# Partner tile scaled one unit later and the scan's first loads as steps of their own, in a two-layer convolution and scan kernel

## The chip, the cores and the metric

The kernel runs on the 8 NeuronCores of one Trainium2 chip, each core on one image of the batch, with no exchange between them. The time is that of the slowest core, in microseconds on the device (us). A profile shows the slowest core of one execution. TensorE is PE (PEld its weight loads), VectorE is DVE, ScalarE is ACT, GpSimd is POOL; SP is the SyncE queue that issues every DMA of this kernel.

## What is computed

The input is 8 images of 64 x 64 pixels with 192 channels. Two layers follow each other. Layer 0 is a projection, a depthwise 3 x 3 convolution, a state-space scan in two directions and an MLP; the change does not touch it. Layer 1 splits the channels in halves. The left half goes through two 3 x 3 convolutions and a 1 x 1 one. The right half is normalised, projected to 192 channels xi and 192 gate channels z, and then:

```
xi = silu(conv(xi, conv2d_w, conv2d_b, groups=D_INNER))
xs4 = concat([x2, flip(x2, -1)], 1)      # 4 directions: rows, columns, both backwards
x_dbl = einsum('bkdl,kcd->bkcl', xs4, x_proj_w)      # 6 steps, 16 B, 16 C
delta = softplus(einsum('bkrl,kdr->bkdl', dts, dt_proj_w) + dt_proj_b)
h = exp(d_t[..., None] * A) * h + (d_t * u_t)[..., None] * b_t[:, :, None, :]
y = einsum('bkdn,bkn->bkd', h, c_t);   ys = ys + Ds * xs4
```

The four directions are added, normalised, gated with silu(z), projected, interleaved with the left half, and the input is added.

## The kernel before, in words

**An order written by hand.** `order()` returns one list of steps (name, index, part). Every engine walks the same list and runs what it has for each step, so the list sets the order of the instructions on each engine and of the DMAs on SP. Between engines there are semaphores only: a wait stands on the waiting engine, in order, and what follows it there waits too.

**The names of the steps.** a and b are layer 0, c its gate and MLP, d the left half of layer 1, e the normalisation, in-projection and depthwise convolution of its right half, f the preparation of the scan, s the scan, g and h the end. `e.inproj(i, 0..3)` projects strip i (512 of 4096 pixels). `e.conv(i, 0..8)` convolves strip i: for strips 4 to 7 PE does five taps for each channel half (96 channels), VectorE the other four and the sum; ScalarE applies silu to strips in pairs, (4, 5) and (6, 7), and SP stores each pair.

**Preparing the scan.** f works in blocks p = 0 to 15: p // 8 is the axis, p % 8 gives the column tile of 1024 pixels and the half of the channels (96). A block serves two directions, forward and backward. `f.project(p, 0..1)` (even p) makes the steps, B and C of 1024 pixels; `f.steps(p, 0..3)` projects the steps, two parts for each direction, and ScalarE takes relu and abs; `f.soft(p, 0..3)` is exp for each direction, then ln, with an addition on POOL and the store of the steps (`dld`); `f.drive(p, 0..1)` multiplies with the input on POOL; `f.rest(p, 0..5)` splits the product in three bf16 parts with PE and ScalarE and stores them (`ptd`), three parts for each direction.

**The scan.** It has 384 units in the order of the list UNITS: direction 0, 1, 3, 2; four column tiles c; six groups d of 32 channels; four groups g, of 16 channels by 8 states = 128 rows and 1024 pixels. `s(u, 0..2)` is a slot. A unit takes a decay on ScalarE (exp of the steps, `s_decay`), an expansion of the driving term by PE into PU, a product with B on VectorE, the scan instruction on VectorE (L1759), a product with C on POOL (L1917), and a sum over states on PE into PY, three slots later (LAG). Four units make a tile v of the output, copied by ScalarE to YS and stored by SP. For units 160 to 379 every fourth product with B is POOL's. The first half of direction 0's channels in a column tile (units 0 to 11) comes from block 0, the second half (12 to 23) from block 1.

The loads: the steps (`fetch_de`, DE <- dld, two units each, three buffers), the driving terms (`fetch_pt`, PTS <- ptd, three DMAs for four units, two buffers), B and C (`fetch_bc`, BRS <- bcd, four DMAs of 512 KB for 24 units, two buffers), and the partner tile (`fetch_partner`, one buffer PA). A partner is what is added to a tile before its sum: for direction 0 the convolved input, which ScalarE has first to scale by Ds (the lines at L1433), for directions 3 and 2 the stored outputs of the directions before. `fetch_partner(v + 1)` is issued in slot 4v + 3 and waits until the first sum of tile v has used PA; PE takes the scaled tile in slot 4v + 3 of tile v.

**Where the stages share memory.** The buffers of stage e lie in the same memory as the scan's rings: its padded image YE and what follows in SC (the steps, decays, states and outputs of the scan), its weights and gate buffers in BRS (B and C) and one gate buffer in PTS. That is why SP waits in `s(0, 0)` for the end of stage e (`X.take_over(sp, "e")`) before it issues the first loads of the scan.

**The order around the start of the scan.** The list `chain[0]` holds all of block 0, both directions, with f.steps and f.soft of block 1 put in; it is merged evenly into the last steps of c and e, so all of it stands ahead of `s(0, 0)`. The rest of block 1 is spread over slots 0 to 4, the following blocks over slots 0 to 16, 16 to 68 and 68 to 160.

Of the kernel before, what the change touches and what calls it, by code (L numbers as in the profile page):

```python
# [83 lines left out]
LAG = 3  # L84
# [20 lines left out]
TURN, JOIN = True, False  # L105


def parts(name, i):


    if name in ("a.load", "a.side", "b.fetch", "b.store", "c.load", "g.load", "h.load", "h.rest"):
        return [TURN]
    return {
        "a.begin": [TURN], "a.turn": [TURN, JOIN], "a.project": [TURN] * 3,
        "a.conv": [TURN] * NTAP + [JOIN],
        "a.silu": [TURN, JOIN], "a.tokens": [TURN] * 4 if i % 3 == 2 else [],
        "b.setup": [TURN] * 8, "b.prepare": [TURN] * 2, "b.mix": [TURN], "b.out": [TURN] * 2,
        "c.begin": [TURN], "c.gate": [TURN] * 6 + [JOIN], "c.outp": [TURN] * 2,
        "c.mlp": [TURN] * 6, "c.mlp2": [TURN] * 4 + [JOIN],
        "d.begin": [TURN], "d.in": [TURN], "d.load": [TURN],  # L120
        "d.conv1": [TURN] * 9 + [JOIN], "d.conv2": [TURN] * 9 + [JOIN], "d.conv3": [TURN, JOIN],
        "e.begin": [TURN] * 2, "e.ln": [TURN] * 5, "e.inproj": [TURN] * 4, "e.conv": [TURN] * 9, "e.image": [TURN],
        "f.begin": [TURN], "f.project": [TURN] * 2 if i % 2 == 0 else [],
        "f.steps": [TURN] * 4, "f.soft": [TURN] * 4, "f.drive": [TURN] * 2, "f.rest": [TURN] * 6,
        "g.mean": [TURN] * 4, "g.var": [TURN] * 3,
        "h.gates": [TURN] * 3, "h.base": [TURN] * 4, "h.final": [TURN] * 5,
    }[name]

# [70 lines left out]
def order():  # L199


    def merged(x, y):
        at = [((n + 0.5) / len(x), 0, n) for n in range(len(x))] + [((n + 0.5) / len(y), 1, n) for n in range(len(y))]
        return [(x, y)[w][n] for _, w, n in sorted(at)]

    mlp, drive = listed(Order.gate_and_mlp), listed(Order.steps_and_drive)
    chain = [[step for name in ("f.project", "f.steps", "f.soft", "f.drive", "f.rest") for step in drive
              if step[:2] == (name, i)] for i in range(2)]
    drive = [step for step in drive if step[1] > 1]

    at = mlp.index(("c.gate", 0, 0))
    mlp = [step for step in mlp if step[:2] != ("c.gate", 0)]
    mlp[at:at] = [("c.gate", 0, p) for p in (0, 2, 4, 1, 3, 5, 6)]
    for n, step in enumerate((("e.begin", 0, 0), ("e.begin", 0, 1))):
        mlp.insert(mlp.index(("c.gate", 0, 6)) + 1 + n, step)

    for i, used in enumerate((("c.outp", 7, 1), ("c.mlp", 7, 5))):
        mlp.insert(max(mlp.index(used), mlp.index(("e.conv", 2 * i + 1, 8))) + 1, ("e.image", i, 0))
    mlp_end = max(mlp.index(("c.mlp2", 7, 4)), mlp.index(("e.image", 1, 0))) + 1

    rows, conv = listed(Order.projection), listed(Order.convolution)
    ahead = rows.index(("a.project", 2, 2)) + 1
    pace = len(conv) / 8 * 5 / (len(rows) - ahead)
    at = [((n, 1), step) for n, step in enumerate(conv)] + [((n * pace, 0), step) for n, step in enumerate(rows[ahead:])]
    first = rows[:ahead] + [step for _, step in sorted(at)]
    first += listed(Order.layer0) + mlp[:mlp_end] + [("f.begin", 0, 0)]
    soon, half = drive.index(("f.rest", 2, 5)) + 1, drive.index(("f.rest", 7, 5)) + 1

    follow = [[(name, 1, q) for q in range(4)] for name in ("f.steps", "f.soft")]
    chain[0][12:12], chain[0][10:10] = follow[1], follow[0]  # L230
    chain[1] = [step for step in chain[1] if step not in follow[0] + follow[1]]
    streams = [(chain[1], 0, 4), (drive[:soon], 0, 16), (drive[soon:half], 16, 68), (drive[half:], 68, 160),
               (listed(Order.left_half), 176, 310)]
    at = [((u + p / 3, 0, 0), ("s", u, p)) for u in range(NU + LAG + 1) for p in range(3)]
    for w, (steps, begin, end) in enumerate(streams):
        at += [((begin + (end - begin) * n / len(steps), 1 + w, n), step) for n, step in enumerate(steps)]
    for i in range(8):
        done = NU - 96 + 24 * (i // 2 + 1) + LAG + 3
        for n, (after, name, p) in enumerate(LAST):
            if i >= 6 and name in ("h.load", "h.rest"):  # L240
                after = -8.6 + 0.4 * (name == "h.rest")
            if i >= 6 and name == "h.base":
                after = -6 + 0.6 * p if i == 6 else -6.4 + p / 10
            at.append(((done + after + 3 * (i % 2), 5 + i, n), (name, i, p)))
    first += merged(mlp[mlp_end:], chain[0])
    return first + [step for _, step in sorted(at)]


# [213 lines left out]
class Tiles:  # L462


    def __init__(self, nc, A, ctx):
# [131 lines left out]


        sc, br = Memory(SC, (ND + NA + NH + NHC) * 1024), Memory(self.BRS, NBR * 4 * 1024)
        self.YE = sc(2 * PADN, 96).rearrange("p (j y x) -> p j y x", j=2, y=PADW)  # L600
        self.XN = [sc(512, 96) for _ in range(2)]
        self.SQ1, self.RS1 = sc(512, 96), sc(512, 96)
# [505 lines left out]
def scalar_steps(K, X):  # L1108
# [296 lines left out]
    def s_slot(u, p):  # L1405
        if p == 0:
            if u == 0:
                s_decay(0)
        if p == 1 and u + 1 < NU and not by_pool(u + 1):
            s_decay(u + 1)  # L1410
        if p == 1 and 2 <= u < NU + 2:
            w = u - 2
            k, c, d, g = UNITS[w]
            gi, e = d * 4 + g, 1023 if k < 2 else 0
            ac.wait_ge(S["s_scan"], w + 1)
            act(K.CR[:, gi:gi + 1], K.H[:, w % NH, e:e + 1], ACT.Copy).then_inc(S["s_last"], 1)
        if p == 1 and by_pool(u + 1):
            s_decay(u + 1)
        if p == 1 and by_pool(u + 2):
            w = u + 2  # L1420
            ac.wait_ge(S["s_mulC"], w - NH + 1)
            ac.wait_ge(S["s_last"], w - NH + 1)
            for q in range(2):
                ac.wait_ge(*X.at("pe_bank", 2 * BY_POOL[w] + q + 1, "s"))
                act(K.H[:, w % NH, strip(q)], X.bank(("s", u, q))[:, :], ACT.Copy).then_inc(S["act_copy"], 1)
        if p == 2:
            if LAG <= u < NU + LAG and (u - LAG) % 4 == 3:
                w, v = u - LAG, (u - LAG) // 4
                ac.wait_ge(S["s_sum"], w + 1)
                if v >= 2:  # L1430
                    ac.wait_ge(S[f"ys{v % 2}"], 16 * (v // 2))
                act(K.YS[:, v % 2, :], K.PY, ACT.Copy).then_inc(S["s_y"], 1)
            if u % 4 == 1 and u // 4 < 24:  # L1433
                v = u // 4
                ac.wait_ge(S["pa"], 16 * (v + 1))
                d = UNITS[4 * v][2]
                act(K.PA[:, :], K.PA[:, :], ACT.Copy, scale=K.DV0[:, 15 + d:16 + d]).then_inc(S["s_pa"], 1)
# [93 lines left out]
def vector_steps(K, X):  # L1531
# [207 lines left out]
    def s_slot(u, p):  # L1739
        if p == 0 and 1 <= u <= NU:  # L1740
# [2 lines left out]
            gi = d * 4 + g  # L1743
            first = c == (0 if k < 2 else 3)
            h, a, x = K.H[:, w % NH, :], K.decays(w), K.PU[:, w % 2, :]
            if by_pool(w):
                x = h
                v.wait_ge(*X.at("po_mul", BY_POOL[w] + 1, "s"))
# [201 lines left out]
def sync_steps(K, X):  # L1950
# [268 lines left out]
    def fetch_partner(v):  # L2219
# [2 lines left out]
        if n:  # L2222
            sp.wait_ge(S["s_sum"], 4 * PARTNERS[n - 1] + 1)
        if k == 0:
            sp.wait_ge(*X.at("xco", 32 * e_silus(7)))
            src = K.xcd[d // 3, 32 * (d % 3):32 * (d % 3) + 32, c * 1024:(c + 1) * 1024].rearrange("r (q n) -> q r n", q=4)
        else:
            summed(UNITS.index((k - 2, c, d, 0)) // 4 + 1)
            src = K.yd[k - 2, d, c]
# [13 lines left out]
        sp.wait_ge(S["ys0"], 16 * ((n + 1) // 2))  # L2243
        sp.wait_ge(S["ys1"], 16 * (n // 2))

    def s_slot(u, p):
        if u == 0 and p == 0:
            X.take_over(sp, "e")
            fetch_bc(0)
            for n in range(NPT):  # L2250
                fetch_pt(n)
            for n in range(ND):
                fetch_de(n)
            fetch_partner(0)
        if p == 1 and u and u % 2 == 0 and u // 2 + ND - 1 < NU // 2:
            fetch_de(u // 2 + ND - 1)
        if p == 2:
            if u % 4 == 2 and NPT <= (u + 6) // 4 < NU // 4:
                fetch_pt((u + 6) // 4)
            if u % 4 == LAG % 4 and 4 < u < NU + LAG:  # L2260
                put((u - LAG) // 4 - 1)
            if u % 24 == LAG and u // 24 + 1 < NU // 24:
                fetch_bc(u // 24 + 1)
            if u % 4 == LAG % 4 and 0 <= (u - LAG) // 4 - COLUMNS < 6:
# [35 lines left out]
    def h_final(i, p):  # L2300
        if p == 4:
# [3 lines left out]
    do = {"a.begin": a_begin, "a.load": a_load, "a.turn": a_turn, "a.silu": a_silu, "a.tokens": a_tokens, "b.setup": b_setup,  # L2305
          "b.fetch": b_fetch, "b.store": b_store, "c.begin": c_begin, "c.load": c_load, "c.mlp2": c_mlp2,
          "d.begin": d_begin, "d.load": d_load, "d.conv3": d_conv3, "e.begin": e_begin, "e.conv": e_conv, "e.image": e_image,
          "e.inproj": e_inproj, "f.project": f_project, "f.soft": f_soft, "f.rest": f_rest, "s": s_slot,
          "g.load": g_load, "h.load": h_load, "h.rest": h_rest, "h.final": h_final}
    return do  # L2310

# [131 lines left out]
```

## Time and profile before

| | us |
|---|---|
| median of 3 runs (lowest to highest) | 2365.18 (2361.31 to 2373.58) |
| the profiled execution, its own time | 2357.39 |
| its span, from the first instruction to the last (core 2) | 2355.6 |
| spans of the 8 cores | 2328.7 to 2355.6 |
| busy: PE / DVE / ACT / POOL | 1806.1 / 1712.0 / 1236.6 / 1456.0 |

The busy times are sums over stages that have different bounds, so a stretch is read by itself: layer 0 with its MLP runs to about 830 us, stage e and the preparation to about 890, the scan from about 910 to 2200, the end after that. Times within the trace are counted from the first instruction. In a timeline a row is start, duration, engine, line, operation, output <- inputs, and in brackets the idle time of the engine before it with what ended it.

### The profile page before, as it was taken

Reading aid. Unit: us, or ns where it says so; the run is one execution under the profiler, and the core shown is the slowest. Engines: PE = TensorE matmul, PEld = TensorE weight load, DVE = VectorE, ACT = ScalarE, POOL = GpSimd, SP = SyncE. Lnnn points to the kernel's source line nnn. Section 1 sums busy time; section 2 is a strip of 40 time slices with the busy share of each in tenths; the row PEclk is TensorE's granted clock in tenths of the full one; section 3 lists DMA queues with packets and bytes.
Section 4 is the critical chain, followed back from the end, with each engine's and each line's share of the span. In section 5 each row is a group of like instructions: output and inputs, shape, how many; then the busy total and the mean of one; then the engine's idle time right before and its main releaser. Section 6 shows DMA issues by size and latency. Waiting matters only on the chain. (4 is left out here: it accounts for less than half of the span.)

```text
span 2355.6 us, 29786 instructions; the slowest of 8 cores (2328.7 to 2355.6 us)
## 1 busy us (share of the span) xinstructions
PE 1806.1 (77%) x9684; PEld 815.4 (35%) x9778; DVE 1712.0 (73%) x1467; ACT 1236.6 (52%) x2228; POOL 1456.0 (62%) x782
## 2 busy tenths in 40 slices
PE   6995999879999795677675766655888878767767
PEld 3554888733334232222221211111222222223425
DVE  2683666432224374789897999899999999989994
ACT  3554555421535465777666665555545554544552
POOL 1123777520010031989786888788889888878883
PEclk9997999989999897888897887777889898878878
DMA  3333444541321136666656656657665568477553
GB/s 96 122 125 107 126 126 126 150 147 56 97 77 34 54 88 145 181 166 180 163 138 168 170 151 166 164 147 158 155 152 132 143 168 183 125 186 176 140 150 92
DMA packets 172736, 319.79 MB, mean 136 GB/s; under 512 B 32124, under 2 KB 89704, under 8 KB 172584
## 3 DMA queue, kind: packets, MB, share of 16 engines
q1 hardware_dynamic: 172584, 317.88, 51.5%
q8 instruction: 81, 1.33, 0.3%
q14 instruction: 71, 0.58, 0.1%
HBM read 226.31 MB, written 91.49 MB: 135 GB/s over the span
## 5 line engine op out<-in xcount | busy, mean ns | idle before, releaser
L1917 POOL TENSOR_TENSOR SC<-SC,BRS 128x1024 f32<-128x1024 f32 x384 | 900.7, 2358 | 216.1 <-DVE SC L1759 105.6
L1759 DVE TENSOR_TENSOR_SCAN SC<-SC,CR,PU 128x1024 f32<-128x1024 f32 x245 | 575.0, 2347 | 74.7 <-ACT SC L1112 44.0
L709 PE MATMUL PU<-PTS,SELB 128*128 128x512 bf16 x594 | 215.9, 440 | 358.2 <-DVE SC L1759 324.2
L1112 ACT ACTIVATE SC<-SC,A 128x1024 f32<-128x1024 f32 x329 | 375.1, 1141 | 136.0 <-DMA SC<-dld 135.7
L1535 DVE TENSOR_TENSOR PU<-PU,BRS 128x1024 f32<-128x1024 f32 x329 | 397.9, 1209 | 38.0 <-PE PU L709 37.8
L709 PE MATMUL PY<-SC,CB 128*32 128x256 f32 x3072 | 282.0, 449 | 2.0 <-ACT YS L1112 1.6
L709 PEld LDWEIGHTS PU<-PTS,SELB 128*128 128x128 bf16 x658 | 52.6, 103 | 541.3 <-issue 534.3
L709 PE MATMUL PU<-RA,RB 128*128 128x64 f32 (+3 forms) x774 | 219.4, 430 | 19.1 <-DVE RA L1535 14.2
L1759 DVE TENSOR_TENSOR_SCAN SC<-SC,PU 128x1024 f32<-128x1024 f32 x84 | 192.1, 2287 | 31.2 <-ACT SC L1112 21.7
L709 PE MATMUL PB<-RA,PX 96*128 96x512 f32 x288 | 169.6, 679 | 2.5 <-issue 1.9
L1848 POOL TENSOR_TENSOR RB<-RA,RB 128x768 f32<-128x768 f32 x64 | 116.0, 1813 | 82.1 <-issue 65.2
L1112 ACT ACTIVATE RA<-PB 96x512 bf16<-96x512 f32 (+4 forms) x241 | 109.9, 465 | 88.7 <-PE PB L709 60.3
L709 PEld LDWEIGHTS PU<-RA,RB 128*128 128x128 f32 (+2 forms) x774 | 116.2, 194 | 106.3 <-issue 89.6
L709 PEld LDWEIGHTS PY<-SC,CB 128*32 128x32 f32 x3072 | 70.7, 118 | 222.6 <-issue 174.2
L1923 POOL TENSOR_TENSOR SC<-SC,BRS 128x1024 f32<-128x1024 f32 x55 | 129.6, 2356 | 12.2 <-ACT SC L1112 11.8
L1112 ACT ACTIVATE SC<-PB 128x512 f32<-128x512 f32 x110 | 61.4, 595 | 134.7 <-remote 71.7
L1870 POOL TENSOR_TENSOR RA<-RA 128x1536 f32<-128x1536 f32 x8 | 27.4, 3419 | 164.9 <-DMA RA<-y0d 164.8
L1538 DVE SCALAR_TENSOR_TENSOR T<-RA,V,T 128x512 f32<-128x512 f32 x96 | 82.7, 861 | 54.7 <-POOL T L1809 52.2
L709 PE MATMUL PB<-RA,RB 128*128 128x64 f32 (+2 forms) x478 | 108.8, 374 | 1.8 <-issue 1.8
L1809 POOL TENSOR_TENSOR T<-T,PX 128x512 f32<-128x512 f32 x24 | 33.2, 1387 | 123.8 <-ACT PX L1112 123.8
L1112 ACT ACTIVATE RA<-PU 128x384 f32<-128x384 f32 (+2 forms) x194 | 74.6, 385 | 65.1 <-DVE PU L1535 44.4
L1759 DVE TENSOR_TENSOR_SCAN SC<-PU,CR,SC 128x1024 f32<-128x1024 f32 x43 | 100.1, 2328 | 6.7 <-ACT PU L1112 3.9
(301 smaller groups left out, 3053.4 us busy)
## 6 DMA issues: line engine op xcount, KB each, us to landing
SC<-dld SPq DMA_DIRECT2D x192, 512.0 KB, 5.6
BRS<-bcd SPq DMA_DIRECT2D x64, 512.0 KB, 10.2
PTS<-ptd SPq DMA_DIRECT2D x288, 64.0 KB, 4.2
ptd<-RA SPq DMA_DIRECT2D x22, 576.0 KB, 4.2
RA<-y0d SPq DMA_DIRECT2D x16, 768.0 KB, 6.2
yd<-YS SPq DMA_DIRECT2D x96, 128.0 KB, 3.7
tkd<-RB SPq DMA_DIRECT2D x32, 262.0 KB, 2.9
RA<-tkd SPq DMA_DIRECT2D x32, 262.0 KB, 3.2
```

The source lines that it names most:

```text
L709: return nc.tensor.matmul(out, w, x, start=start, stop=stop, skip_group_check=True)
L1112: return ac.activation(out, in_, f, **kw)
L1535: return v.tensor_tensor(out, a, b, op)
L1538: return v.scalar_tensor_tensor(out, a, s, b, op0, op1)
L1759: v.tensor_tensor_scan(h, a, x, 0.0 if first else K.CR[:, gi:gi + 1], MUL, ADD).then_inc(S["s_scan"], 1)
L1809: po.tensor_tensor(o, o, o8, ADD).then_inc(S["side"], 1)
L1848: po.tensor_tensor(K.MM[u % 2].rearrange("p (h t) -> p h t", h=6), K.EE[u % 2].rearrange("p (h t) -> p h t", h=6), K.GS[u % 2].unsqueeze(1 ...
L1870: po.tensor_tensor(K.Y0, K.Y0, K.Y1, ADD).then_inc(S["c_ysum"], 1)
L1917: po.tensor_tensor(K.HC[:, w % NHC, :], K.H[:, w % NH, :], K.BR[:, (w // 24) % NBR, 1, w % 2, :], MUL).then_inc(S["s_mulC"], 1)
L1923: po.tensor_tensor(K.H[:, w % NH, :], K.H[:, w % NH, :], K.BR[:, (w // 24) % NBR, 0, w % 2, :], MUL).then_inc(S["po_mul"], 1)
```

## The change

The three loads at the start of the scan become steps of their own, `s.first(0, 0..2)`, put into the list after e.conv(5, 8), e.conv(6, 4) and e.conv(7, 3); each waits on SP for what it overwrites. Stage e's buffers in BRS start 4096 columns later, in the half that holds the second set of B and C. Ahead of the scan the list holds only `opening`: of block 0 direction 0 alone. `second`, with the rest of block 0 and all of block 1 but no projection, is spread over slots 0 to 5.5; the following blocks up to f.rest(2, 5) start at slot 2 instead of 0. ScalarE waits for the whole convolution before its first decay, VectorE for the in-projection before its first scan, and SP's wait for all of stage e moves to slot 3. The partner tile of direction 0 is scaled in slot 4v + 2 instead of 4v + 1, behind the copy of the tile before, and its fetch waits for the strips it reads instead of all.

```diff
@@ order
-    chain = [[step for name in ("f.project", "f.steps", "f.soft", "f.drive", "f.rest") for step in drive
-              if step[:2] == (name, i)] for i in range(2)]
+    opening = [("f.project", 0, 0), ("f.project", 0, 1), ("f.steps", 0, 0), ("f.steps", 0, 1), ("f.soft", 0, 0),
+               ("f.soft", 0, 2)] + [("f.drive", 0, 0), ("f.rest", 0, 0), ("f.rest", 0, 1), ("f.rest", 0, 2)]
+    second = [step for step in drive if step[1] == 0 and step not in opening]
+    second = [step for name in ("f.steps", "f.soft", "f.drive") for step in second if step[0] == name] + \
+        [("f.steps", 1, q) for q in range(4)] + [("f.soft", 1, q) for q in range(4)] + \
+        [step for step in second if step[0] == "f.rest"] + \
+        [step for name in ("f.drive", "f.rest") for step in drive if step[:2] == (name, 1)]
...
-    follow = [[(name, 1, q) for q in range(4)] for name in ("f.steps", "f.soft")]
-    chain[0][12:12], chain[0][10:10] = follow[1], follow[0]
-    chain[1] = [step for step in chain[1] if step not in follow[0] + follow[1]]
-    streams = [(chain[1], 0, 4), (drive[:soon], 0, 16), (drive[soon:half], 16, 68), (drive[half:], 68, 160),
+    streams = [(second, 0, 5.5), (drive[:soon], 2, 16), (drive[soon:half], 16, 68), (drive[half:], 68, 160),
...
-    first += merged(mlp[mlp_end:], chain[0])
+    late = mlp[mlp_end:]
+    some = late.index(("e.conv", 6, 0))
+    late = merged(late[:some], opening) + late[some:]
+    for n, used in enumerate((("e.conv", 5, 8), ("e.conv", 6, 4), ("e.conv", 7, 3))):
+        late.insert(late.index(used) + 1, ("s.first", 0, n))
+    first += late
@@ Tiles.__init__
         sc, br = Memory(SC, (ND + NA + NH + NHC) * 1024), Memory(self.BRS, NBR * 4 * 1024)
+        br(4 * 1024)
@@ scalar_steps, s_slot
             if u == 0:
+                ac.wait_ge(*X.at("half", 16, "e"))
                 s_decay(0)
...
-            if u % 4 == 1 and u // 4 < 24:
+            if u % 4 == 2 and u // 4 < 24:
@@ vector_steps, s_slot
+            if w == 0:
+                v.wait_ge(*X.at("e_p", 32))
@@ sync_steps, fetch_partner
-            sp.wait_ge(*X.at("xco", 32 * e_silus(7)))
+            sp.wait_ge(*X.at("xco", 32 * e_silus(2 * c + 1)))
@@ sync_steps
-    def s_slot(u, p):
-        if u == 0 and p == 0:
-            X.take_over(sp, "e")
+    def s_first(_, p):
+
+        if p == 0:
             fetch_bc(0)
+        if p == 1:
+            sp.wait_ge(*X.at("half", 12, "e"))
+            for n in range(ND):
+                fetch_de(n)
+        if p == 2:
+            sp.wait_ge(*X.at("zo1", 64))
             for n in range(NPT):
                 fetch_pt(n)
-            for n in range(ND):
-                fetch_de(n)
             fetch_partner(0)
+
+    def s_slot(u, p):
...
+            if u == LAG:
+                X.take_over(sp, "e")
             if u % 24 == LAG and u // 24 + 1 < NU // 24:
                 fetch_bc(u // 24 + 1)
```

## Rows read from the trace of the kernel before

**Rows 1.** Stretches: us, busy us (instructions) of each engine, granted clock, DMA share, GB/s.

```profile
833.00:887.00 54.00, 51.52 (x118) 19.62 (x118) 39.08 (x36) 38.18 (x52) 21.03 (x8) 0.97 0.30 88
887.00:911.00 24.00, 2.32 (x5) 1.29 (x7) 1.23 (x1) 4.47 (x3) 0.00 (x0) 0.53 0.91 204
911.00:997.00 86.00, 65.77 (x249) 23.54 (x251) 58.55 (x35) 69.88 (x113) 61.52 (x27) 0.85 0.59 157
997.00:1270.00 273.00, 187.31 (x868) 56.46 (x876) 236.94 (x137) 184.20 (x311) 219.92 (x94) 0.86 0.63 166
1270.00:1770.00 500.00, 331.07 (x1660) 96.69 (x1691) 469.63 (x272) 288.15 (x493) 422.54 (x180) 0.80 0.63 157
```

The engines in a row of the stretches are PE, PEld, DVE, ACT, POOL, in this order.

**Rows 2.** Timeline of VectorE, end of the convolution and first product and scan.

```profile
852.85 8.24 DVE L1538 SCALAR_TENSOR_TENSOR RB<-SC,V,RB 96x512 f32<-96x512 f32 x3
...
862.30 2.31 DVE L1538 SCALAR_TENSOR_TENSOR RB<-SC,V,RB 96x512 f32<-96x512 f32 x3
...
886.19 0.68 DVE L1535 TENSOR_TENSOR RB<-RB,PU 96x512 f32<-96x512 f32 x1
909.35 1.23 DVE L1535 TENSOR_TENSOR PU<-PU,BRS 128x1024 f32<-128x1024 f32 x1 [22.48 <-PE PU L709]
912.48 2.29 DVE L1759 TENSOR_TENSOR_SCAN SC<-SC,PU 128x1024 f32<-128x1024 f32 x1 [1.89 <-ACT SC L1112]
```

**Rows 3.** Timeline of SP, the first loads of the scan.

```profile
891.32 4.30 SPq L1960 DMA_DIRECT2D BRS<-bcd  x4
895.66 7.20 SPq L1960 DMA_DIRECT2D PTS<-ptd  x6
902.91 1.80 SPq L1960 DMA_DIRECT2D SC<-dld  x3
```

**Rows 4.** Timeline of ScalarE, last silu, table load, first decay, two activations of 512.

```profile
888.30 1.91 ACT L1112 ACTIVATE RB<-RB 96x2048 f32<-96x2048 f32 x1
890.23 1.28 ACT L1335 ACT_TABLE_LOAD   x1
911.30 1.15 ACT L1112 ACTIVATE SC<-SC,A 128x1024 f32<-128x1024 f32 x1 [19.79 <-DMA SC<-dld]
...
918.30 1.26 ACT L1112 ACTIVATE XT<-PB,V 96x512 f32<-96x512 f32 x2
```

**Rows 5.** Waits of ScalarE from 911 to 997: us, times, longest us.

```profile
ACT PA L1112 <- DMA PA<-xcd: 7.5, 1, 7.5
```

**Rows 6.** Timeline of VectorE, the four long stalls from 997 to 1270.

```profile
1052.68 2.35 DVE L1759 TENSOR_TENSOR_SCAN SC<-SC,CR,PU 128x1024 f32<-128x1024 f32 x1 [3.52 <-ACT SC L1112]
...
1145.48 2.35 DVE L1759 TENSOR_TENSOR_SCAN SC<-SC,CR,PU 128x1024 f32<-128x1024 f32 x1 [5.44 <-ACT SC L1112]
...
1163.72 2.35 DVE L1759 TENSOR_TENSOR_SCAN SC<-SC,CR,PU 128x1024 f32<-128x1024 f32 x1 [3.04 <-ACT SC L1112]
...
1247.36 2.35 DVE L1759 TENSOR_TENSOR_SCAN SC<-SC,CR,PU 128x1024 f32<-128x1024 f32 x1 [11.10 <-ACT SC L1112]
```

**Rows 7.** Timeline of ScalarE, one scaling of a partner tile.

```profile
1244.64 0.51 ACT L1112 ACTIVATE PA<-PA,DV 128x256 f32<-128x256 f32 x1 [14.54 <-DMA PA<-xcd]
```

**Rows 8.** Timeline of PE ahead of the scan.

```profile
833.25 1.38 PE L709 MATMUL PU<-SC,BRS 96*96 96x512 f32 x2 [4.02 <-ACT SC L1112]
...
851.31 1.02 PE L709 MATMUL PB<-XI,RA 128*128 128x512 f32 x2
...
879.51 4.45 PE L709 MATMUL PU<-SC,BRS 96*96 96x512 f32 x10
```

**Rows 9.** Timeline of POOL, an addition of f.soft in the scan.

```profile
941.44 2.37 POOL L1895 TENSOR_TENSOR XT<-XT 96x1024 f32<-96x1024 f32 x1 [2.25 <-ACT XT L1112]
```

**Rows 10.** Timeline of SP, the partner tile's load behind four of B and C.

```profile
1226.51 4.07 SPq L1960 DMA_DIRECT2D BRS<-bcd  x4
1230.68 0.74 SPq L1960 DMA_DIRECT2D PA<-xcd  x1
```

**Rows 11.** The page's DMA issues: KB each, median us from issue to landing.

```profile
BRS<-bcd SPq DMA_DIRECT2D x64, 512.0 KB, 10.2
```

More of the change, by code:

```diff
@@ L125, in parts @@
         "g.mean": [TURN] * 4, "g.var": [TURN] * 3,
+        "s.first": [TURN] * 3,
         "h.gates": [TURN] * 3, "h.base": [TURN] * 4, "h.final": [TURN] * 5,
@@ L2307, in sync_steps @@
           "d.begin": d_begin, "d.load": d_load, "d.conv3": d_conv3, "e.begin": e_begin, "e.conv": e_conv, "e.image": e_image,
-          "e.inproj": e_inproj, "f.project": f_project, "f.soft": f_soft, "f.rest": f_rest, "s": s_slot,
+          "e.inproj": e_inproj, "f.project": f_project, "f.soft": f_soft, "f.rest": f_rest, "s.first": s_first, "s": s_slot,
           "g.load": g_load, "h.load": h_load, "h.rest": h_rest, "h.final": h_final}
```

## The prediction

> **What bounds the kernel now.** I read the spans first, then stretches of the span by engine, then the timelines of the engines around the start of layer 1's scan, then what VectorE and ScalarE wait for. In the long middle of the scan VectorE is the bound: 469.6 of 500 us busy from 1270 to 1770 [rows 1]. A unit of the scan is one product (1.23 us) and one scan instruction (2.29 us early, with nothing carried) [rows 2], 3.56 us from start to start when nothing is late. What is lost lies before: VectorE is busy 58.6 of 86 us from 911 to 997, 236.9 of 273 from 997 to 1270, and from 887 to 911 it does next to nothing [rows 1].
>
> The hole from 887 to 911 has one cause. The depthwise convolution ends at 886.19 + 0.68 = 886.87 and the next VectorE instruction starts at 909.35, after 22.48 us of idle; the first scan instruction starts at 912.48 [rows 2]. In between SP issues the scan's first loads one behind the other, the four of B and C from 891.32, the six of the driving terms to 902.86, then the three of the steps to 904.71 [rows 3]; ScalarE's first decay waits 19.79 us for such a load and starts at 911.30 [rows 4]. Nobody computes; all wait for loads that are issued only when the whole convolution is stored.
>
> From 911 to 997 (35 VectorE instructions, 17.5 units) ScalarE is the bound: 69.9 of 86 us busy [rows 1], in order, with 7.5 us more of idle in one wait for a partner tile [rows 5]. From 997 to 1270 four VectorE stalls, 3.52, 5.44, 3.04 and 11.10 us, all released by a decay of ScalarE, make 23.1 us [rows 6]; the last stands right behind 14.54 us in which ScalarE waits for a partner tile [rows 7].
>
> **Part 1: the convolution ends earlier.** Ahead of the scan the change keeps one half of block 0 (direction 0, one half of the channels). It moves into the scan f.steps(0,2), (0,3), f.steps(1,0..3), f.soft(0,1), (0,3), f.soft(1,0..3), f.rest(0,3..5) and f.drive(0,1), with three step stores and one driving-term store on SP. PE is nearly full ahead of the scan, 51.5 of 54 us [rows 1]. It loses six projections of two instructions at 1.02 (6.1 us) and, for f.rest, two more such pairs (2.0; a few shorter ones I leave out): 8.1 us. A wait of 4.02 us before e.inproj(6,1) [rows 8] goes too, because ScalarE now empties e.inproj(6,0) before it copies f.project(0,0). VectorE loses contention: three taps take 2.31 us alone and 8.24 beside POOL's additions and products [rows 2], and of the eight such POOL operations that run there now two stay. PE's last taps start at 879.51 and take 4.45, so they end at 883.96 [rows 8]; less 8.1 and 4.0 that is 871.9, and VectorE's end follows by 0.7 to 2.9. I take 874 for the end of the convolution, 13 us earlier. Lower bound of this gain: the PE wait stays and part of the 8.1 turns into waits for f.rest(0,0), 6 us. Upper bound 15.
>
> **Part 2: the first loads overlap the convolution.** The buffers of the convolution stage move to the upper half of BRS, so the lower half can be loaded while it runs. The loads of B and C stand behind the store of strips 4 and 5, then the three step loads, then the six driving terms and the partner tile. With the convolution as in part 1 strips 4 and 5 are done near 857 (four halves of 4.4 us before 874) and stored near 860, so the loads are issued from 860 to 874, at the prices of [rows 3]: 4.3, 1.8, 7.2. The first tile's terms are issued by 870 and, landing as now some 9 us after their third issue (near 899.3 now, product at 909.35), permit the product at 878 to 879. ScalarE, after the convolution, has silu 1.91, a table load 1.28 and the first decay 1.15 [rows 4], perhaps a table load ahead of silu: 878.4 to 879.7. First scan at 879.5 instead of 912.48: **33 us earlier**, 13 of them from part 1. Bounds: 22 if the loads land 11 us later than this, 36 if all is tight.
>
> The added waits: ScalarE's for the whole convolution stands behind a silu that waits for it anyway; VectorE's for the in-projection ends some 20 us before; SP's for strips 0 to 5 comes after it waited for their silu; SP's for the last gate store meets one that goes out before the silu of strips 4 and 5, as it stands in the order. Behind each the whole scan is queued on that engine, but each is met when reached: zero. Were one not, the loads would slip by it, which the lower bound above holds. The large wait moved to slot 3 on SP has B and C of the next column tile and the partner tile behind it; all it names is done by then. Zero.
>
> **Part 3: the moved work comes back in the scan.** On ScalarE 16 activations of 512 columns at 0.63 (1.26 for two) and 7 of 1024 at the 1.15 of a decay [rows 4] make 18.1 us. The stretch holds 69.9 busy, 7.5 of partner wait and 8.6 of other waits. In the new order the partner scaling comes after more work and one unit later, so the 7.5 go. 69.9 + 18.1 = 88.0 without any wait, 96.6 if the 8.6 stay, against 86 now. I take 94, since the other waits are for PE, which is given 8.1 us more work as well: **8 us back**. Ends: 2 (all waits vanish) and 20 (unit loads late behind the four added SP stores, as in rival 1). POOL gets six operations of 2.37 [rows 9] (the two of f.drive(1) run ahead of the scan now, as POOL has nothing to wait for in its first slot) on 61.5 of 86 [rows 1]: 75.7, below ScalarE, so it costs nothing while it does not fall three tiles of the output ring behind.
>
> **Part 4: the scaling one unit later.** At slot 4v+1 ScalarE has made decays up to unit 4v+2 when it stops for the tile; at 4v+2 it has made one more, so VectorE gets one more unit of 3.56 us before it starves. PE needs the scaled tile at slot 4v+3, which is unchanged and still later. Of the four stalls that gives 3.52 + 3.56 + 3.04 + 3.56 = **13.7 us**. Ends: 5 (the tile's fetch slips along with the rest) and 23.1 (all vanish). Why not all: the tile is issued at 1230.68 behind four loads of 512 KB and ScalarE is released at 1244.64 [rows 7, 10], 14 us later, and one such load alone takes 10.2 us to land [rows 11].
>
> The Trainium skill, DMA: Bandwidth & Descriptors, section Anatomy of one DMA, fits a transfer as 2.0 us plus bytes over 436e3 per us (on another issuing path). By that, an estimate, one 512 KB load would take 3.2 us and four with the partner tile 7.1; the row has 14, so the measurement decides here. By that fit all four stalls would go, and the sum would be some 9 us larger.
>
> **Sum.** 33 - 8 + 13.7 = 38.7 us less. VectorE bounds the rest, so it carries to the end. The profiled execution took 2357.4 (span 2355.6); it lies 7.8 below the median of the runs shown, 2365.2. From its own time: 2318.7; at the median's level 2326.5, rounded to **2326**.
>
> **Rivals.** (1) *The start of the scan pays more.* SP is in order, and the added stores wait for ScalarE and POOL ahead of the loads for units 6 to 15. A step load issued by 904.71 lets a decay start at 911.30 [rows 3, 4], 6.6 us later. If two or three pairs of units wait that long, part 3 costs 20 to 25 and not 8: 2338 to 2343. For it: ScalarE saturated, SP in order. Against it: loads are issued some units ahead. Chance 0.14. (2) *The loads do not get ahead.* SP comes to them only when the convolution is nearly over, because ScalarE's silu of strips 4 and 5 is late: of the 33 only 13 and a few us stay, 18 in all with parts 3 and 4: 2347. Against it: that silu waits for nothing after VectorE's strips. Chance 0.06. (3) *All partner stalls vanish*, because the tile is fetched earlier too: the copy of the finished outputs now stands ahead of the scaling on ScalarE, and the fetch behind that copy's store on SP. Then part 4 is 23.1 and the sum 48: 2317. Chance 0.12. The fit of the Trainium skill's page DMA: Bandwidth & Descriptors points the same way. (4) *Slower: the scaling becomes PE's last arrival.* PE's partner product waits for the scaling two units (7.1 us) later than ScalarE may make it, three (10.7) before. Where ScalarE lags VectorE by more than 7.1 us, PE stops before the next unit's expansion. It decides against the change once it takes 46.7 / 24 = 1.9 us from each of the 24 tiles, a lag of 9 us all along; at 2.5 us it gives 2379. Against it: ScalarE is busy 184 of 273 us after 997 [rows 1]. Chance 0.04. (5) *No difference.* Part 1 gives 13, the loads only 10 of their 20, part 3 takes its 20 and part 4 gives its 5: a gain of 8, 2357. Chance 0.04.
>
> **How the numbers follow.** Forecast 0.60, rivals as given. The forecast's own ends, one term at a time at its end: 2317 to 2338. The range leaves out the slower case, the no-change case, half of rival 2 and the far ends: 2308 to 2347. A change of under 0.5% (11.8 us) can hardly be told from none. Faster 0.90 (all but the two last rivals, less 0.02 for the worse half of rival 2), same 0.06, slower 0.04.
>
> **What would show it.** Right: VectorE's idle stretch before the first product falls from 22.5 to under 8 us; first scan near 880; B and C loads issued before the convolution's last VectorE instruction; unit 17 some 94 us after the first scan; ScalarE's long waits for partner tiles become shorter by a unit and stay only behind the groups of four loads. Wrong: first scan after 890, ScalarE waiting for step loads among the first 16 units, or PE waiting for the scaling.

## The result, and the profile after

The changed kernel takes 2348.6 us (median of 6 runs) beside 2371.2 for the kernel before: ratio 0.990, 95% interval 0.986 to 0.994, some 24 us less. Timed again beside the experiments it gave 0.995 (0.991 to 0.999). The profiled execution took 2342.6, with a span of 2340.8 on core 2, again the slowest core. The forecast was 2326, in a range of 2308 to 2347: the direction holds, the time lies 1.6 us above that range, and the gain is a little over half of the 39 us summed up. Executions in which one die (cores 0 to 3, or 4 to 7) ran at a lower clock are left out of the ratios, not of the medians; the profile of e2 below is one, and its cores 0 to 3, the undisturbed die, are read.

The convolution of the kernel before as one stretch of core 2 (columns as in [rows 1]):

```profile
827.80:886.90 59.10, 52.94 (x122) 19.98 (x120) 43.04 (x43) 40.31 (x55) 21.03 (x8) 0.97 0.30 88
```

And stretches of core 2 after the change, the convolution, the hole behind it and the first units, then a piece out of the convolution:

```profile
829.10:882.50 53.40, 48.47 (x102) 18.08 (x102) 31.59 (x43) 24.77 (x32) 5.32 (x2) 0.90 0.44 106
882.50:897.00 14.50, 2.52 (x6) 1.10 (x7) 1.32 (x3) 5.62 (x4) 0.00 (x0) 0.64 0.92 231
897.00:991.00 94.00, 74.27 (x255) 27.25 (x253) 57.26 (x33) 83.05 (x131) 70.01 (x31) 0.86 0.53 143
...
852.00:859.50 7.50, 7.16 (x10) 2.63 (x11) 6.19 (x9) 3.67 (x6) 0.28 (x1) 0.54 0.00 1
```

The convolution is 5.7 us shorter. The hole behind it has shrunk from 24 us [rows 1] to 14.5, and in it the DMA engines are busy 0.92 of the time: the loads are now early, but not yet there. Behind it ScalarE is busy 83 of 94 us. The timeline of VectorE shows the hole itself, where [rows 2] had 22.48 us of idle, and two more behind it:

```profile
881.83 0.68 DVE L1545 TENSOR_TENSOR RB<-RB,PU 96x512 f32<-96x512 f32 x1 [0.80 <-PE PU L718]
895.59 1.23 DVE L1545 TENSOR_TENSOR PU<-PU,BRS 128x1024 f32<-128x1024 f32 x1 [13.08 <-PE PU L718]
896.93 2.29 DVE L1771 TENSOR_TENSOR_SCAN SC<-SC,PU 128x1024 f32<-128x1024 f32 x1
...
914.86 1.23 DVE L1545 TENSOR_TENSOR PU<-PU,BRS 128x1024 f32<-128x1024 f32 x1 [6.13 <-PE PU L718]
...
927.69 1.23 DVE L1545 TENSOR_TENSOR PU<-PU,BRS 128x1024 f32<-128x1024 f32 x1 [9.21 <-PE PU L718]
```

SP's timeline, to be set against [rows 3]:

```profile
867.09 0.79 SPq L1972 DMA_DIRECT2D xcd<-RB  x2
867.97 5.35 SPq L1972 DMA_DIRECT2D BRS<-bcd  x4
873.42 4.82 SPq L1972 DMA_DIRECT2D SC<-dld  x3
878.34 7.69 SPq L1972 DMA_DIRECT2D PTS<-ptd  x6
```

And PE's, the first product of f.rest(0,0) and the first expansion:

```profile
852.34 2.02 PE L718 MATMUL PB<-RA,CB 96*96 96x512 f32 x2 [2.20 <-POOL RA L1918]
854.15 0.63 PE L718 MATMUL PB<-RA,MINUS 96*96 96x512 bf16 x1
854.58 3.62 PE L718 MATMUL PU<-SC,BRS 96*96 96x512 f32 x4
...
859.88 4.46 PE L718 MATMUL PU<-SC,BRS 96*96 96x512 f32 x10
...
894.48 1.86 PE L718 MATMUL PU<-PTS,SELB 128*128 128x512 bf16 x4 [12.76 <-DMA PTS<-ptd]
```

B and C are issued from 868, ahead of the convolution's end as forecast, but 8 us later than forecast; the driving terms stand behind the seven loads of 512 KB of B, C and steps, are issued from 878 and let PE go at 894.5. The issue table for 866 to 897 says the same: from issue to landing 11.8, 16.2 and 11.5 us.

```profile
BRS<-bcd SPq DMA_DIRECT2D x4, 512.0 KB, 11.8
...
SC<-dld SPq DMA_DIRECT2D x3, 512.0 KB, 16.2
PTS<-ptd SPq DMA_DIRECT2D x6, 64.0 KB, 11.5
```

In the scan three long stalls stay on core 2, one unit later than in [rows 6] (1053.50 is unit 32, the others 56 and 80), and the one of 3.04 us is gone:

```profile
1053.50 2.35 DVE L1771 TENSOR_TENSOR_SCAN SC<-SC,CR,PU 128x1024 f32<-128x1024 f32 x1 [4.89 <-ACT SC L1121]
1147.06 2.35 DVE L1771 TENSOR_TENSOR_SCAN SC<-SC,CR,PU 128x1024 f32<-128x1024 f32 x1 [6.88 <-ACT SC L1121]
1244.97 2.35 DVE L1771 TENSOR_TENSOR_SCAN SC<-SC,CR,PU 128x1024 f32<-128x1024 f32 x1 [10.33 <-ACT SC L1121]
```

Core 2 alone misleads there. Its VectorE waits for ScalarE's decays between 1000 and 1330 for 24.7 us, where it had 26.5; core 5 has 11.8, where it had 25.7 (core 5 after):

```profile
DVE SC L1771 <- ACT SC L1121: 11.8, 6, 6.3
```

Between units 17 and 96 core 2 gained 2 us, the other seven 7 to 17. So below times are medians over the 8 cores, from the trace of each run: from the first VectorE instruction of e.conv(4,0) to the end of the convolution (conv) and to the start of the scan instruction of unit n (u0 and so on), with the ratio to the kernel before on the same chip. The kernels that begin with e are those of the next section.

```
                   conv   u0    u3    u6    u17   u48   u96   u200  u383   ratio (95%)
before             59.2   83.7  98.7 115.0 166.1 287.0 478.8 846.4 1479.6
after              53.4   67.3  85.0 113.6 160.9 278.2 462.4 827.6 1464.6  0.990 (0.986-0.994)
e7_changed_again   53.4   65.6  84.1 112.9 159.7 277.3 460.0 827.2 1459.7  0.995 (0.991-0.999)
e1_scale_early     53.4   65.9  84.3 112.8 165.8 283.8 477.4 843.9 1481.2  0.998 (0.996-1.001)
e12_scale_alone    59.2   84.0  99.0 114.6 164.3 278.6 461.3 825.3 1456.4  0.990 (0.987-0.994)
e4_loads_alone     59.2   72.8  89.1 104.7 157.8 272.7 456.6 824.5 1458.9  0.991 (0.987-0.995)
e5_moved_alone     53.4   80.5  98.4 127.0 174.1 289.9 472.6 837.9 1469.5  0.999 (0.996-1.001)
e3_terms_first     53.4   63.4  77.3 106.1 153.2 270.6 458.3 825.2 1453.7  0.990 (0.987-0.993)
e8_own_wait        53.4   59.2  74.2 103.0 149.6 268.3 453.8 820.3 1452.8  0.987 (0.983-0.991)
e10_spread         53.4   59.2  73.8  94.5 150.4 268.3 453.6 820.0 1452.9  0.987 (0.983-0.991)
e11_rest_later     52.3   61.1  80.3 109.1 154.9 273.7 457.6 823.7 1462.5  0.989 (0.986-0.992)
e9_own_old_work    59.2   65.1  81.2  97.4 146.7 260.7 441.1 806.3 1440.8  0.983 (0.980-0.987)
```

The first scan starts 16.4 us earlier and not 33; 11.2 of it are gone by unit 17; and between units 17 and 96 another 11.2 come in. What is left at unit 96, 16.4 us, and at the last unit, 15 to 20, lies between what the two ratios give (24 and 12 us).

### The profile page after: what moved, and what is told of

It is laid out like the page before. It is cut to its first block and busy times, and to the rows that moved or that the text cites. A ratio compares the mean times of both kernels' runs of the same rounds, so it can differ in the third digit from the quotient of the medians.

```text
span 2340.8 us, 29883 instructions; the slowest of 8 cores (2314.7 to 2340.8 us)
## 1 busy us (share of the span) xinstructions
PE 1815.7 (78%) x9778; PEld 813.6 (35%) x9778; DVE 1699.1 (73%) x1467; ACT 1238.0 (53%) x2228; POOL 1455.4 (62%) x782
## 5 line engine op out<-in xcount | busy, mean ns | idle before, releaser
L1771 DVE TENSOR_TENSOR_SCAN SC<-SC,CR,PU 128x1024 f32<-128x1024 f32 x245 | 574.9, 2347 | 71.0 <-ACT SC L1121 39.1
L718 PE MATMUL PU<-PTS,SELB 128*128 128x512 bf16 x658 | 231.0, 438 | 342.1 <-DVE SC L1771 328.9
L718 PE MATMUL PU<-RA,RB 128*128 128x64 f32 (+3 forms) x774 | 214.4, 424 | 16.7 <-DVE RA L1545 14.0
L1771 DVE TENSOR_TENSOR_SCAN SC<-SC,PU 128x1024 f32<-128x1024 f32 x84 | 192.1, 2287 | 31.9 <-ACT SC L1121 22.8
L1121 ACT ACTIVATE PU<-SC,A 128x1024 f32<-128x1024 f32 x55 | 61.3, 1115 | 79.9 <-DVE SC L1771 79.7
```

Of the source, the lines that this page charges most:

```text
L718: return nc.tensor.matmul(out, w, x, start=start, stop=stop, skip_group_check=True)
L1121: return ac.activation(out, in_, f, **kw)
L1771: v.tensor_tensor_scan(h, a, x, 0.0 if first else K.CR[:, gi:gi + 1], MUL, ADD).then_inc(S["s_scan"], 1)
```

## The experiments

**The scaling of the partner tile.** Undone in the changed kernel (e1), and done alone in the kernel before (e12):

```diff
-            if u % 4 == 2 and u // 4 < 24:
+            if u % 4 == 1 and u // 4 < 24:
```

> The changed kernel with the scaling of the partner tile back in slot 4v + 1; all else as changed. Theory A (drain: a partner tile behind the four loads of B and C lands when the DMA engines have moved what is queued ahead of it, so it does not matter which slot waits for it): within 4 us of the changed kernel, 0.988 to 0.993 of the kernel before, VectorE's long stalls at units 31, 55 and 79 instead of 32, 56 and 80 and of 3 to 11 us as before. Theory B (the prediction's: one unit of cover for each of four stalls): 13.7 us slower than the changed kernel, 0.996 of the kernel before, and stalls 3.5 us longer each than in the changed kernel.

> The kernel before with the scaling of the partner tile one unit later and nothing else. If part 4 of the prediction holds by itself, it gives 13.7 us (5 to 23): a ratio of 0.994 (0.990 to 0.998), gained between units 17 and 96, with the first scan where it was (84). Rival: the scaling later is worth something only with the other parts; ratio 0.998 to 1.002.

e1: 0.998, so without the scaling the rest of the change is worth nothing that can be measured. e12: 0.990, as much as the whole change, and the largest gain that was expected of it. Most of the gain stands where the prediction put it: from unit 17 to 96 e12 needs 297.0 us, the kernel before 312.7, and the first scan is where it was; where the other 7.5 of its 23.2 us at the last unit come from, before unit 17 and behind unit 96, was not looked into. ScalarE's waits for partner tiles from 905 to 1310, on the slowest core of e12 (54.6 us in 11 waits, longest 14.5, in the kernel before):

```profile
ACT PA L1112 <- DMA PA<-xcd: 25.1, 7, 10.8
```

**The partner tile's place in the queue.** Its fetch ahead of the four loads of B and C instead of behind them (e2):

```diff
-            if u % 24 == LAG and u // 24 + 1 < NU // 24:
-                fetch_bc(u // 24 + 1)
             if u % 4 == LAG % 4 and 0 <= (u - LAG) // 4 - COLUMNS < 6:
                 fetch_columns((u - LAG) // 4 - COLUMNS)
             if u % 4 == 3 and (u + 1) // 4 in PARTNERS:
                 fetch_partner((u + 1) // 4)
+            if u % 24 == LAG and u // 24 + 1 < NU // 24:
+                fetch_bc(u // 24 + 1)
```

> The changed kernel with the partner tile's load issued ahead of the four loads of B and C in its slot instead of behind them. Theory A (drain): the tile lands within 6 us of its issue, ScalarE's waits of 6.8, 8.5 and 13.9 us for it fall below 2, and VectorE gains 10 to 20 us by unit 96: 0.982 to 0.986 of the kernel before. Rival (what starves VectorE there is every load behind the four, the steps too): the stalls stay 4 to 10 us long, and the decays ahead of them wait for step loads instead of standing behind the scaling: 0.989 to 0.992.

0.9995 (0.997 to 1.002): the gain is lost, which neither theory had. Up to unit 96 it is not: from unit 17 to 96 e2 needs 296 to 302 us on cores 0 to 3, where the changed kernel has 299 to 310. There ScalarE hardly waits for the partner tile now, but more for the steps, which stand behind the same four loads; its waits for loads from 890 to 1310, e2 on core 2 (the changed kernel has 36.1 us for the partner tile there, longest 13.9, and 9.5 for the steps):

```profile
ACT SC L1121 <- DMA SC<-dld: 21.0, 11, 6.5
...
ACT PA L1121 <- DMA PA<-xcd: 7.6, 4, 3.2
```

So in these units the four loads hold up what stands behind them, the steps in place of the tile. The loss comes later, in units 192 to 288 (direction 3, whose partners are stored outputs): e2 needs 325 to 331 us on cores 0 to 3, the changed kernel 315 to 317. The swap has also put the four loads behind SP's wait for the partner tile: at unit 195 they are issued 14.6 us after the start of unit 192's scan, 8.5 in the changed kernel, and VectorE's waits for decays in that stretch are 13.8 us and not 3.0 (core 2). That this wait is the cause fits, but was not tested by itself.

**The order of the first loads.** B, driving terms, two step loads, C, third step load, partner tile (e3); and then a semaphore for B alone (`of_b`), so that the first product does not wait for C, for which POOL alone waits (e8):

```diff
@@ s_first on SP, all of it at p == 0
+            fetch_bc(0, (0,))
+            sp.wait_ge(*X.at("zo1", 64))
+            for n in range(NPT):
+                fetch_pt(n)
+            sp.wait_ge(*X.at("half", 12, "e"))
+            for n in range(2):
+                fetch_de(n)
+            fetch_bc(0, (1,))
+            fetch_de(2)
+            fetch_partner(0)
@@ e8 also, VectorE's product
-        v.wait_ge(S[f"bc{n % 2}"], 64 * (n // 2 + 1))
+        v.wait_ge(*of_b(n))
```

> The changed kernel with its first loads in another order: B, then the six driving terms, two step loads, C, the third step load, the partner tile. Theory A (drain at some 205 GB/s; the driving terms stood behind 3.6 MB): the first product starts 0 to 8 us after the convolution's last instruction instead of 13, near 888, the first scan near 890, and the 6 us stay at unit 17: 0.986 to 0.988 of the kernel before. Rival (ScalarE's queue behind its last silu sets the start): first scan 4 to 6 us earlier, but units 6 to 17 at the same times as in the changed kernel, 0.990.

> The order of loads B, driving terms, two step loads, C, third step load, partner tile, and VectorE's first product waits for B alone, by a semaphore of its own; only POOL waits for C. If the wait of 8.2 us behind the convolution, which remained with that order, was for the last of C in the queue of 4 MB, the wait falls under 5 us, the first scan comes 59 to 61 us after e.conv(4,0) instead of 63.4, and unit 17 at 149 to 151 instead of 153. Rival: all loads in flight share the DMA engines, so B and the driving terms land no sooner than C, and the first scan stays at 63.

e3 brought the first scan 4 us forward, and its product then waited for the last of C (VectorE, core 2):

```profile
891.29 1.23 DVE L1545 TENSOR_TENSOR PU<-PU,BRS 128x1024 f32<-128x1024 f32 x1 [8.22 <-DMA BRS<-bcd]
```

In e8 that is gone (VectorE, core 5; the first row is the convolution's last):

```profile
875.32 0.68 DVE L1545 TENSOR_TENSOR RB<-RB,PU 96x512 f32<-96x512 f32 x1 [0.80 <-PE PU L718]
876.94 1.23 DVE L1545 TENSOR_TENSOR PU<-PU,BRS 128x1024 f32<-128x1024 f32 x1 [0.94 <-PE PU L718]
881.78 2.29 DVE L1776 TENSOR_TENSOR_SCAN SC<-SC,PU 128x1024 f32<-128x1024 f32 x1 [3.60 <-ACT SC L1121]
...
907.92 1.23 DVE L1545 TENSOR_TENSOR PU<-PU,BRS 128x1024 f32<-128x1024 f32 x1 [8.87 <-PE PU L718]
```

From the convolution's end to the first scan it is 5.8 us, set by ScalarE's chain of table loads, silu and decay. B and the driving terms, issued first, are there at the convolution's end, though the DMA engines stay busy with the rest until 887; the rival (all loads in flight share alike) falls. The Trainium skill, DMA: Bandwidth & Descriptors, section Queues, rings and completion order, says that each DMA engine consumes what one issuing engine queued on it in the order queued; the trace agrees: the product that waits for B alone starts 0.94 us behind the convolution, where the one that waited for C too had 8.22. The last row is unit 4, whose wait belongs to the moved work, below.

**The work that moved.** The old preparation ahead of the scan, with the early loads and the later scaling (e4); the moved work and the later scaling, with the loads at the scan's start (e5); the old preparation with B's own semaphore and the loads in nearly the better order, the two step loads ahead of the driving terms (e9):

```diff
@@ e4, e9: opening and second are undone
+    late = merged(late, chain[0])
@@ e5: the early loads are undone
-    for n, used in enumerate((("e.conv", 5, 8), ("e.conv", 6, 4), ("e.conv", 7, 3))):
-        late.insert(late.index(used) + 1, ("s.first", 0, n))
+    late += [("s.first", 0, n) for n in range(3)]
```

> The changed kernel with the order of the preparation as before (all of block 0, f.steps and f.soft of block 1 ahead of the scan), so the early loads, the later scaling and the moved buffers without the moved work. Theory C (the moved work gives ahead of the scan about what it takes in it): convolution ends at 886 to 892 as before, first scan 897 to 902, unit 17 some 84 us after it, 982 to 986, so 7 to 10 us better than the changed kernel: 0.985 to 0.988 of the kernel before. Rival (the loads can only be early because the work was moved: the driving terms of block 0 are stored too late): first scan at 905 or later, 0.993 or more.

> Scaling one unit later and the moved work stay, the first loads go back to the start of the scan. If the early loads are what brings the first scan forward, the convolution still takes 53.4 us, the hole behind it is 24.5 us again as before, and the first scan starts 78 us after e.conv(4,0) where the changed kernel has 67; the moved work then takes its 11 us by unit 17 (172), and the ratio is 0.995 to 0.997. Rival: ScalarE and PE do the moved work in the longer hole, which would then cost nothing; unit 17 near 161 and a ratio of 0.990 to 0.992, the early loads being worth nothing.

> No work moved into the scan, early loads in the order B, two step loads, driving terms, C, third step load, partner tile, product waits for B alone, scaling one unit later. If the moved work only shifts time from ahead of the first scan to behind it, the convolution takes 59.2 us, the first scan comes at 66 to 68 and unit 17 at 151 to 153, level with the kernel beside it that moves the work, or 2 us ahead of it. Rival: moving the work is worth the 6 us of the convolution, and unit 17 comes at 156 or later.

On the same chip the changed kernel ran once more (e7):

> The changed kernel itself, on the chip of the three kernels beside it, so that they can be set against it. Expected of every theory: a ratio to the kernel before of 0.990 (0.986 to 0.994), as in the first comparison; first scan, in the median of the cores, 67 us after the start of e.conv(4,0).

e5 gives up nearly all of the scaling's gain: 0.999 where the scaling alone has 0.990; its unit 17 comes 10 us later than in e12. e4 and the changed kernel are level, and e7 (0.995) is behind e8 and e9. e9 is the best of all, 0.983, ahead of both kernels and of e8: its first scan starts 6 us later than e8's, at unit 17 it is 3 us ahead and at unit 96 it is 13 us ahead. From the first scan to unit 17 the kernels with the moved work and the later scaling need 90 to 94 us, those without the moved work 80 to 85. The stretch of e9 from the first scan to about unit 17, on its slowest core:

```profile
889.30:970.00 80.70, 58.84 (x216) 21.39 (x217) 55.10 (x32) 64.15 (x104) 55.91 (x24) 0.86 0.64 174
```

ScalarE has 64.2 us of work there and 83.1 with the moved work: the moved work is 18.9 us. ScalarE is what the scan waits for, in part through PE: in the changed kernel from 897 to 991 VectorE waits 16.0 us for decays and 20.3 for PE's expansions, and of PE's own 19.7 us of waits ScalarE ends 16.7 (core 2).

**Less of it at once.** e8 with the moved work spread, and the work of the next column tile, but for its projections, begun later (e10):

```diff
-    streams = [(second, 0, 5.5), (drive[:soon], 2, 16), ...
+    streams = [(second, 0, 6.6), (drive[:2], 2, 2.5), (drive[2:soon], 5, 16), ...
```

> The kernel with the loads in the order B, driving terms, two step loads, C, and the product waiting for B alone, with the moved work spread over 6.6 units and not 5.5 and the work of the next column tile (but for its projections) begun at unit 5 and not 2. If the 29 us that units 3 to 6 took were the two lists of work on top of each other on ScalarE and PE, these units take 20 to 24, and unit 17 comes up to 5 us earlier than 149.6. Rival: ScalarE is full to unit 17 whatever the order, and unit 17 stays at 149 to 150.

Units 3 to 6 fell from 28.8 us to 20.7, as expected, but unit 17 came no earlier (150.4). The rival holds: the work is only shifted within the stretch, which fits a ScalarE that is busy 81 of 88 us there in e8 (core 5).

**The stop for POOL in the convolution.** f.rest(0,0..2) behind e.conv(6,1) (e11):

```diff
-    late = merged(late[:some], opening) + late[some:]
+    late = merged(late[:some], opening[:7]) + late[some:]
+    late[late.index(("e.conv", 6, 2)):late.index(("e.conv", 6, 2))] = opening[7:]
```

> The changed kernel with f.rest(0,0..2) taken out of the middle of the convolution and put behind e.conv(6,1); nothing else differs. If the convolution ended 6 us earlier and not the 13 forecast because PE stood 2.2 us for POOL's product in f.rest(0,0) and then ran at half clock, those 5 to 6 us come back: it takes 47 to 49 us and not 53.4. The driving terms are stored later, so the first scan need not gain: 63 to 68 us after e.conv(4,0). Rival: the convolution is bound by its own taps on PE and VectorE, and still takes 53 us.

The theory fell: the convolution takes 52.3 us and not 47 to 49. The stop for POOL is gone from PE's timeline, but other waits and clock steps fill the place: on core 1 PE idles 4.7 of 52.3 us, at a mean granted clock of 0.93. What did come is the first scan, 6.2 us earlier: strips 4 and 5 are stored sooner, so B and C are issued 31.9 us after the start of the convolution (core 1) and not 38.9 (core 2 of the changed kernel).

## Why the prediction was too large

**Part 1 (13 us forecast, 5.8 measured).** It landed on its lower bound (6), and mainly for the reason given there. PE's work fell by 4.5 us on core 2 (52.94 to 48.47) and not by 8.1, in part because 7.5 us of it ran at a granted clock of 0.54, near the lower of its two levels (1.2 of 2.4 GHz): four taps in 3.62 us there, ten in 4.46 right after. The wait of 4.02 [rows 8] did not go, it fell to 2.3; PE idles 4.9 us where it idled 6.2, 2.2 of them now for POOL's product. To take the wait's end as certain was the mistake; e11 shows that taking out the new wait does not give the rest either.

**Part 2, the failed step: "The first tile's terms are issued by 870 and, landing as now some 9 us after their third issue (near 899.3 now, product at 909.35), permit the product at 878 to 879."** With the convolution's end at 882.5 the first product came 13.1 us behind it, and the forecast had a first scan 5.5 us behind. The first scan at 896.9 is past the 890 that the prediction named as a sign of being wrong, and 16.4 us lie outside its bounds of 22 to 36. Two things were left out. The terms stood last: issued from 878 to 886, behind 3.7 MB, at a DMA share of 0.92. And the first product waits for C too, by a semaphore that counts all four loads. The row of the hole [rows 1] had shown it already: 0.91 of the DMA engines at 204 GB/s in the hole; the 4 MB at that rate are 20 us (an estimate), whenever they are issued. e8 settles it (e3, the order alone, gives half): in the right order, and with a wait for B alone, the hole is 5.8 us, as forecast, with not a byte less to load.

The Trainium skill, DMA: Bandwidth & Descriptors, section Anatomy of one DMA, whose fit the prediction quoted (an estimate of 3.2 us for one load of 512 KB), is off here too: the loads of B and C at the scan's start took a median of 11.8 us, and 11.0 before the change.

**Part 3 (8 us forecast, 11.2 measured).** Right in kind and near in size: the moved work on ScalarE is 18.9 us (18.1 forecast), and unit 17 comes 93.6 us after the first scan (94 forecast). That SP's loads would be late (rival 1) did not happen: the largest waits are for PE's expansions (the 6.13 and 9.21 above). The first is stuck behind eight products of the next column tile's projection, the second behind a product of f.rest, and both groups had to wait for ScalarE first, the second longer (PE, core 2):

```profile
907.70 6.69 PE L718 MATMUL PB<-RB,RA 96*128 96x512 f32 x8 [1.09 <-ACT XI L1121]
...
922.39 0.66 PE L718 MATMUL PB<-RA,MINUS 96*96 96x512 bf16 x1 [4.77 <-ACT RA L1121]
```

That the later scaling takes the 7.5 us of partner wait out of this stretch holds too, near enough: with the scaling early (e1) the stretch takes 99.9 us, 6 more. What the prediction did not ask is whether 11 us back are more than what moving the work brings. They are: 5.8 us at the convolution against 9 to 13 behind it.

**Part 4 (13.7 us forecast; 11.2 in the changed kernel, 15.7 alone, between units 17 and 96).** Right in kind and place; alone it gave more in the whole, 24 us by e12's ratio. Rival 3, the vanishing of all stalls, did not happen. e1 and e12 also rule out that the slot makes no difference because the loads ahead of the tile set its time. PE does wait for the scaling now, 31.0 us in 8 waits on core 2, which the prediction named as a sign that it is wrong. But it waited 37.8 us in 9 for the copy of the tile before at the same place, and VectorE waits for PE's expansions no more than it did, 1.8 us between 1000 and 1330 (2.0 before): PE's wait is the partner stop itself, and rival 4 did not come. (Its limit of 1.9 us a tile left out the 8 us of part 3; by the forecast's own gain it is 38.7 / 24 = 1.6.) PE's waits from 900 to 1330, core 2, before and after:

```profile
PE PY L709 <- ACT YS L1112: 37.8, 9, 11.9
```

```profile
PE PY L718 <- ACT PA L1121: 31.0, 8, 12.0
```

So of the 38.7 us the start lacks 16.6 (7.2 by part 1, 9.4 by part 2), part 3 takes 3.2 more and part 4 gives 2.5 less: 16.4 are left at unit 96, and 15 to 20 at the last unit. The kernel before, too, took 6 us more beside the change (2371.2) than the 2365.2 that the forecast starts from; without these the time would lie inside the range, with the start's 16.6 us missing all the same. The net gain is part 4's: the early loads in this order and the moved work cancel. A part of a lead also fades later. At unit 28 ScalarE's decay is done 3.2 us (e12) or 3.6 us (e9) before the scan needs it, 0.8 in the changed kernel and 0.0 in e8 (medians over cores), and units 28 to 31, with a partner stop, take 17.5, 17.1, 19.1 and 19.7 us: where ScalarE was full until unit 17 it has no lead when the stop comes. That fits but was not tested. Open too: why e4's lead of 6.5 us over e12 at unit 17 is under 1 us at unit 200.

## What to carry to other kernels

An earlier issue is worth its time only as far as the DMA engines have room: before moving loads, divide the bytes in front of the one that is waited for by the rate that the trace shows, put that one first, and give it a semaphore of its own. Work that is moved behind a start costs what the engine there lacks, so read the busy time of that stretch first: here 70 of 86 us on ScalarE had no place for 18 more. When a change has several parts, try the smallest alone: one line gave all of the gain.

## What was not expected of the hardware

With the DMA engines full, the loads that stood first in the queue were there first, instead of all sharing alike: order, and a wait for the first of them alone, moved the first scan from 67.3 to 59.2 us (e8). A wait of 2.2 us on PE was followed by 7.5 us at a mean granted clock of 0.54, and taking it out shortened the convolution by 1.1 us only. And the slowest core's trace can be the one that gained least: core 2 gained 2 us between units 17 and 96 where the median gained 11.
